# Two pieces of the value products and scores for the maximum a unit further ahead, in TensorE's order of an attention unit

## What was changed

The order of PE's work within one step of the loop changes. The scores for the maximum of unit n+1 are now all filled in step n (before: two spans of unit n and two of unit n+1), the 24 value products are cut into two pieces of 12 with two spans of maxima and two of exponentials between them, and the second exponential span stands behind the second maximum span. What DVE, ACT, POOL and the DMA queues do is unchanged, and so are the buffers.

```diff
-            def weigh_values(n):
+            AV_CUT = [0, PC, 2 * PC]
+
+            def weigh_values(n, part):
...
-                pe.wait_ge(s_conv, n + 1)
-                if n:
-                    pe.wait_ge(s_ao, n)
-                for c in range(2 * PC):
+                if part == 0:
+                    pe.wait_ge(s_conv, n + 1)
+                    if n:
+                        pe.wait_ge(s_ao, n)
+                for c in range(AV_CUT[part], AV_CUT[part + 1]):
                     last = mm(ps[:, OUT_BANK, 0:w], p_t[n % NPT][:, c, :], v_q[:, c, a:a + w],
                               start=(c == 0), stop=(c == 2 * PC - 1))
-                last.then_inc(s_av, 1)
+                if part == 1:
+                    last.then_inc(s_av, 1)
...
-            for_max(0, 0)
-            for_max(0, 1)
-            for_exp(0, 0)
-            for_exp(0, 1)
+            for j in range(NM):
+                for_max(0, j)
 
             for n in range(NTILE + 4):
-                if n >= 2:
-                    for_exp(n - 1, 0)
-                    for_exp(n - 1, 1)
-                for_max(n, 2)
-                for_max(n, 3)
+                for_exp(n - 1, 0)
+                for_max(n + 1, 0)
...
-                weigh_values(n - 4)
-                for_max(n + 1, 0)
+                weigh_values(n - 4, 0)
+                for_max(n + 1, 1)
+                for_exp(n - 1, 1)
                 for_exp(n - 1, 2)
-                for_max(n + 1, 1)
+                for_max(n + 1, 2)
+                weigh_values(n - 4, 1)
+                for_max(n + 1, 3)
```

## The computation

```python
q = _fq_sym(q, axis=-1)
k = _fq_sym(k, axis=-1)
v = _fq_sym(v, axis=2)
attn = jnp.einsum('bhqd,bhkd->bhqk', q, k)
attn = jax.nn.softmax(attn.astype(jnp.float32), axis=-1)
attn = _fq_unsigned(attn, axis=-1)          # round(255 * p / max p) of each row
out = jnp.einsum('bhqk,bhkd->bhqd', attn, v)
...
x = x + jnp.tanh(g_xattn[0]) * _L0_xattn_ref(_layernorm(x, axis=-1), ctx_2048, ...)
x = x + jnp.tanh(g_ffn[0]) * _L0_ffn_ref(_layernorm(x, axis=-1), ...)
```

## The kernel as it stood

| | |
|---|---|
| median of 3 runs | 1150.7 us (1149.89 to 1155.46) |
| profiled execution | 1151.49 us, span 1149.9 us |
| PE busy over the span | 976.2 us (85%) |
| DVE | 650.7 us (57%) |
| ACT | 509.0 us (44%) |
| POOL | 461.7 us (40%) |
| TensorE clock granted, mean | 0.973 of full speed |

### One profiled run, no edit

How to read it: one execution, slowest core, us unless ns; L and a number is a source line. 1 busy time by engine, 2 the same in 40 slices (tenths; PEclk the granted TensorE clock), 3 DMA queues, 4 the chain that set the end, 5 groups by cost and what they waited for, 6 DMA issues and landing times.

```text
span 1149.9 us, 16600 instructions
## 1 busy us (share of the span) xinstructions
PE 976.2 (85%) x5718; PEld 522.0 (45%) x5719; DVE 650.7 (57%) x1140; ACT 509.0 (44%) x1072; POOL 461.7 (40%) x352
## 2 busy tenths in 40 slices
PE   6999998777777777777777768999999999999993
PEld 3334443233333333433343334655556566565651
DVE  5876676677777777777777755482111111111146
ACT  2022222388878887888788854211122121212110
POOL 1053343056667767676566650017111111111155
PEclk9999999899999999999999988899999999999996
DMA  9921333577888878778566544305363655564145
GB/s 333 196 103 75 106 101 100 128 136 146 171 163 163 183 170 163 170 175 162 110 116 107 87 80 158 156 37 189 135 219 141 219 206 180 195 226 141 55 140 156
DMA packets 264496, 172.45 MB, mean 150 GB/s; under 512 B 239344, under 2 KB 239344, under 8 KB 262128
## 3 DMA queue, kind: packets, MB, share of 16 engines
q1 hardware_dynamic: 250016, 124.67, 45.2%
q0 software_dynamic: 14416, 46.94, 11.7%
HBM read 68.67 MB, written 44.63 MB: 99 GB/s over the span
## 4 chain that ended last, share of the span: by engine, by line
PE 41%; POOL 28%; issue 15%; DVE 10%; DMA 3%; ACT 1%; POOLq 0%; SPq 0%; DVEq 0%; ACTq 0%
POOL arena_a L1343 24%; PE ps L684 16%; PE ps L704 9%; PE ps L553 5%; PE ps L530 5%; POOL expert_in L1355 2%; PE ps L654 2%; POOL expert_in L1347 2%; PE ps L714 1%; DVE v_q L1264 1%; PE ps L695 1%; DVE proj_i L1003 1%; PE ps L512 1%; DVE amax L997 1%; DVE proj_d L1014 1%
## 5 line engine op out<-in xcount | busy, mean ns | idle before, releaser
L1043 DVE TENSOR_REDUCE span_max<-ps 128x1 f32<-128x481 f32 (+2 forms) x400 | 351.6, 905 | 94.3 <-PE ps L570 81.1
L858 ACT ACTIVATE arena_a<-ps,exp_bias,q_step 128x962 uint8<-128x962 f32 (+1 forms) x288 | 331.5, 1157 | 91.1 <-PE ps L570 63.6
L1343 POOL CAST arena_a<-arena_a 128x3072 bf16<-128x3072 uint8 x100 | 274.7, 2747 | 182.3 <-DMA arena_a<-arena_a 181.9
L570 PE MATMUL ps<-arena_a,q_t 128*128 128x481 bf16 (+1 forms) x864 | 207.6, 372 | 87.5 <-ACT arena_a L858 49.8
L684 PE MATMUL ps<-arena_a,xt 128*128 x544 | 172.3, 460 | 1.8 <-issue 1.8
L570 PEld LDWEIGHTS ps<-arena_a,q_t 128*128 128x128 bf16 x864 | 71.8, 98 | 195.6 <-ACT arena_a L858 85.3
L1202 DVE TENSOR_TENSOR proj_d<-ps,proj_f 128x352 f32<-128x352 f32 x48 | 25.2, 524 | 204.2 <-ACT proj_f L893 204.2
L704 PE MATMUL ps<-arena_a,proj_r 128*128 (+3 forms) x288 | 133.6, 600 | 0.7 <-ACT proj_r L899 0.7
L899 ACT COPY proj_r<-ps 128x128 f32<-128x128 f32 x144 | 28.4, 270 | 227.2 <-PE ps L695 227.2
L684 PEld LDWEIGHTS ps<-arena_a,xt 128*128 128x128 f32 x544 | 100.7, 190 | 61.0 <-issue 17.8
L570 PE MATMUL ps<-arena_b,q_t 128*128 128x481 bf16 (+1 forms) x288 | 69.0, 369 | 27.9 <-ACT arena_a L858 17.1
(11 more groups left out here) (168 smaller groups left out, 965.3 us busy)
## 6 DMA issues: line engine op xcount, KB each, us to landing
arena_a<-in_w_up SPq DMA_DIRECT2D x18, 1408.0 KB, 6.3
arena_a<-in_w_down SPq DMA_DIRECT2D x18, 768.0 KB, 8.5
key_parts<-parts SPq DMA_DIRECT2D x23, 512.0 KB, 2.6
expert_in<-proj_r POOLq DMA_DIRECT2D x42, 256.0 KB, 2.9
xt<-expert_in POOLq DMA_DIRECT2D x36, 256.0 KB, 2.9
expert_out<-xt POOLq DMA_DIRECT2D x34, 256.0 KB, 2.3
arena_a<-in_ctx_t SPq DMA_DIRECT2D x3, 1536.0 KB, 14.2
expert_out<-proj_r POOLq DMA_DIRECT2D x17, 256.0 KB, 3.4
```

The lines of the kernel that those rows point to most:

```text
L570: last = mm(ps[:, bank + b, 0:w], q_t[:, head, t * P:(t + 1) * P], k_t[head % NK][:, a:a + w], start=True, stop=True)
L858: nc.scalar.activation(halves[:, :, a:a + w], ps[:, bank:bank + 2, 0:w], ACT.Exp, bias=exp_bias[:, n % 2:n % 2 + 1], scale=step_of, accum_ ...
L1043: v.tensor_reduce(span_max[:, n % 2, j:j + 1], ps[:, bank:bank + len(blocks), 0:w], AX.XY, ALU.max).then_inc(s_max, 1)
L1343: p.tensor_copy(p_t[n % NPT].rearrange("p c q -> p (c q)").rearrange("p (j i) -> p j i", j=2), pt_u8[n % NT8].rearrange("p (i j) -> p j i" ...
```

## Expected

PE's order of serving the other engines was taken to bound the attention. Savings of 20 and 23 us, together 43, less 1 or 2 for a later start, gave 1109 us, between 1085 and 1136.

## On the chip

New time over old: 0.946, so faster.

The changed kernel takes 1090.57 us (median of 4 runs, 1088.22 to 1091.76) against 1152.72 us before in the same job: ratio 0.946, 95% interval 0.943 to 0.949, which is 62 us less. The profiled execution took 1090.71 us, with a span of 1089.2 us. The instructions are as many as before (16,600) and so is their work: DVE was busy 650.7 us and is busy 650.2, POOL 461.7 and 460.9, ACT 509.0 and 500.4; PE shows 11 us more (976.2 and 987.5). What went is idle time.

A forecast was written before the change was run, and what follows sets the result against it.

The forecast's parts named there:

- What bounded the attention: PE's serving order: the third maximum span is filled behind an exponential span awaiting its bank; DVE loses about 0.84 us a unit.
- The cut of the value products: In PE's step: half of the value products no longer stands before a refill; no size of its own given.
- The floor of a unit: In the attention units: DVE's own work becomes the floor, about 3.75 us a unit (4.6 less 0.84).
- the remainder: In each attention unit: some 0.2 us of waits stay above DVE's own work, giving 3.95 us.
- the units behind the stores: 38 units after the zeroing stores, DMA engines 60% busy: 0.6 us saved each, 23 us together.
- The zeroing stretch: Some 58 units with zeroing stores, DMA engines 83% busy (3.8 us of a unit): only 0.35 us saved each, 20 us.
- The later start of the first exponential: At the start of the attention: the first exponential begins later, taking 1 or 2 us off the gain.
- The way to the other side: Value products awaiting late transposes stall DVE and ACT by the order's saving plus 0.2 us a unit: 1170 us; slower: 0.07.

## Afterwards

### Why the prediction was right, and which term was too small

**What bounded the attention: right, and shown.** The prediction said that no engine was full and that PE's order was the limit: the span that DVE's third reduction needed stood behind an exponential span whose bank ACT still held. Its 1.19 us for PE's wait there is the idle time of the weight loads; the matmuls stood 0.73 us, and DVE 0.82 us. The main cause of the 62 us is that this refill no longer stands behind a bank that is not free. Shown by the smallest edit: in the kernel before, exchanging these two spans alone brought 1150.8 us to 1085.8, 65 us less, and a unit, over the 58 units in which POOL also issues one zeroing store each (zeros written ahead for the experts' rows), from 4.60 to 3.99 us, the same 3.99 as in the changed kernel. The changed kernel reaches it in another way: its maxima run a unit ahead, so the exponential spans in front of them belong to an earlier unit. No run put the wait back into it; that the same wait is gone is read from its trace, where the matmuls' wait for ACT goes from 60.1 us to no row at all and DVE's wait for scores from 0.84 to 0.17 us a unit. That distance is a means and not needed: the exchange has none of it.

The prediction did not say why a wait of 0.8 us on two engines sets the whole unit. The trace of the kernel before has it, in the lines of the same unit:

```profile
405.09 1.16 ACT L858 ACTIVATE arena_a<-ps,exp_bias,q_step 128x962 uint8<-128x962 f32 x1 [0.65 <-PE ps L570]
...
406.39 1.20 PE L570 MATMUL ps<-arena_a,q_t 128*128 128x481 bf16 x5 [0.73 <-ACT arena_a L858]
...
408.63 1.60 PE L570 MATMUL ps<-arena_a,q_t 128*128 128x482 bf16 x7 [0.46 <-DVE span_max L1043]
...
409.66 1.16 ACT L858 ACTIVATE arena_a<-ps,exp_bias,q_step 128x962 uint8<-128x962 f32 x1 [0.65 <-PE ps L570]
```

ACT reads its third exponential span (405.09) and frees a bank; PE then fills the next exponential span and, behind it, the third maximum span (406.39); DVE reduces that (407.41) and frees a bank; PE then fills the next unit's first maximum span and, behind it, ACT's next third exponential span (408.63); and ACT reads again at 409.66. In the unit shown this loop of handovers took 4.57 us, a whole unit, although DVE and ACT were each busy about 80% of it. Exchanging the two spans takes ACT's read and one refill out of DVE's part of the loop.

The Trainium skill, PSUM — Partial Sum Buffer, in Engine vs sequencer instructions, says that matmuls start and complete in program order while a weight load may overlap matmuls in flight. The trace agrees on the order: in a unit of the changed kernel at 402 us PE waited 1.10 us for POOL at twelve value products, and DVE and ACT then waited 0.56 and 1.40 us for spans that stood behind them.

**The cut of the value products: counted as a help, worth nothing.** The prediction named, beside the order, that half of the products no longer stands before a refill. The cut alone left the kernel at 1150.5 us (ratio 0.998 to 1.001), since PE then waited for DVE's bank in place of multiplying (63.3 us in all, 38.0 before): the products stand beside the loop above and not in it. With the cut taken out of the changed kernel again, and all products in the later place, it took 1082.7 us, 8 us less than with two pieces.

**The floor of a unit: about right, the remainder too large.** The prediction took 3.75 us for DVE's own work as the floor and 0.2 us of waits on top, 3.95 us. Without zeroing stores a unit of the changed kernel takes 3.76 us (units 8 to 41, stores moved away) and 3.81 us (units 66 to 99, as changed); with the products in one piece it took 3.67 us there. So 3.75 us was not quite a floor: it is the unit less DVE's wait for scores, and DVE's busy time alone was 0.789 x 4.60 = 3.63 us. For the units behind the stores the prediction had 0.6 us saved each; measured were 0.75 over 33 units, 25 us.

**The zeroing stretch: the term that was mis-sized.** The prediction saw that the DMA engines were 83% busy, 3.8 us of a unit, and took 0.25 us off the gain for it: 0.35 us in each of 58 units, 20 us. Measured were 0.61 us, 35 us. That the stores lengthen a unit was right, and 0.25 us was about their cost: moving them to other units made 3.76 us out of 4.02 where they had been, and took 3.81 to 3.98 us where they went. The gain was too small because this 0.25 us was put on top of the 0.2 us for other waits (and of 0.05 us, from 0.65 us taken as 0.6), which makes a unit of 4.25 us. The other waits hardly came: the floor and one allowance would have been 3.75 + 0.25 = 4.0 us, and 3.99 was measured. In the traces the stores' cost shows as the value products' wait for late probabilities, which the prediction named beside the full DMA engines: 7.5 us of PE's time with the stores and 0.8 without, from 505 to 620 us of two runs, and 3.4 us and none from 280 to 380 us. Whether the probabilities are late by the transfers or also by the 0.54 us that POOL spends on issuing each store stays open; the DMA engines were full (0.99) in one of the two stretches and not (0.93) in the other.

**The sum.** The prediction had 20 + 23 - 1 or 2 = some 42 us and 1109 us, with 58 and 38 of the 100 units; all 42 others at 0.6 us would have made 25 in place of 23. The stretches gave 35 + 25 and 1 us net in the first units, 61 us in the trace and 62 between the medians. The later start of the first exponential was seen, 2.3 us at the first widening, and was made up by unit 8.

**The way to the other side.** The prediction's rival was that the value products, earlier in the step, wait for late transposes and stall both engines by more than the order saves. Such stalls exist (9.8 us of PE's waits at the products between 250 and 600 us, up to 1.3 us each; a transpose lands in 4.5 us, 4.0 before), but stay far from the gain. A reason may be that a longer unit gives the transposes more time, so that the wait limits itself; this is argued from the order and was not tried.

**What stays open.** It is not known why the changed kernel is some 5 us behind the single exchange (1085.8 us) and 8 behind its own form with whole products (1082.7 us). They were measured in different jobs, and the intervals of the last two touch. The traces put the difference outside the units with stores, which take 3.99, 3.99 and 4.01 us: the whole products gained 1.4 us up to the first store and 4.6 behind the last (118.4 us to the last widening, 123.0 with two pieces), the exchange 3.4 and 2.3. ACT's wait for spans is 21.0 us with the early first piece and 9.9 without, but no run shows that this is the cause.

### What to carry to other kernels

When one engine feeds two consumers in a fixed order, look for a refill that stands behind another whose buffer is not free yet, and order refills by the time at which their banks come free; exchanging two lines did here what a deeper pipeline and a cut did. Follow the handovers round once: where a loop of them is as long as the unit (here 4.57 us), look there for the time, even if no engine in it is full. When such a wait went here, the new unit was the busiest engine's own time and one allowance for what came late (3.75 + 0.25 us); an allowance for each wait that could be thought of came out too long. Cutting a long block on the feeding engine gave nothing here, because the refill behind it could not have started earlier.

### What the runs showed of the hardware

The 16 DMA engines held a busy share of 0.98 to 1.02 over stretches of 60 to 230 us with transposes and plain stores mixed, at 194 to 197 GB/s; a reading above 1 says that the share is good to some hundredths only. In the same 100 us of two runs that differ in the stores alone, a transpose landed in 4.6 us with them (share 0.99, 196 GB/s) and in 4.1 us without (0.83, 136 GB/s). The stores cost 0.17 to 0.26 us a unit.
